# Four layer normalisations written out as one pipeline over sequences, with half of the tiles scaled by ScalarE

## The diff under test

The moments of sequence b + 1, the aggregation of sequence b and the scaling of sequence b - 1 follow each other on VectorE, in code without loops. The tiles `st` and `mv` now have a place for every sequence, so the first semaphore needs no start value and its block goes. The copy of the means goes too: the scaling reads `mv`. A new small operation forms -mean * rstd, and ScalarE scales tiles 2 and 3 of each sequence with it as its bias, while VectorE scales tiles 0 and 1.

```diff
@@ -57,39 +57,56 @@
 
     with ExitStack() as ctx:
         sb = lambda n, s, d=F32: ctx.enter_context(nc.sbuf_tensor(name + n, s, d))
-        st = sb("st", [P, 4, 6]); mv = sb("mv", [P, 4, 2]); mean = sb("mean", [P, B, 4]); ve = sb("ve", [P, B, 4]); rs = sb("rs", [P, B, 4]); mh = sb("mh", [P, 4])
-        names = "stats passed aggr eps rstd done power_set"
+        st = sb("st", [P, B, 4, 6]); mv = sb("mv", [P, B, 4, 2]); ve = sb("ve", [P, B, 4]); rs = sb("rs", [P, B, 4]); off = sb("off", [P, B, 4]); mh = sb("mh", [P, 4])
+        names = "stats aggr eps rstd offset power_set done kept"
         S = {n: ctx.enter_context(nc.semaphore(name + n)) for n in names.split()}
-        start_at_one(nc, S, "eps")
+        Xv = X[:].rearrange("p (b j) c -> p b j c", b=B)
         with nc.Block() as block:
             @block.vector
             def _(v):
-                Xv = X[:].rearrange("p (b j) c -> p b j c", b=B)
-                with v.Fori(0, B) as b:
-                    v.wait_ge(S["eps"], b + 1)
+                def moments(b):
                     for j in range(4):
-                        m = nc.vector.bn_stats(st[:, j, :], Xv[:, b, j, :])
+                        m = nc.vector.bn_stats(st[:, b, j, :], Xv[:, b, j, :])
                     m.then_inc(S["stats"], 1)
+
+                def spread(b):
                     v.wait_ge(S["stats"], b + 1)
-                    v.sem_inc(S["passed"], 1)
                     for j in range(4):
-                        m = nc.vector.bn_aggr(mv[:, j, :], st[:, j, :])
+                        m = nc.vector.bn_aggr(mv[:, b, j, :], st[:, b, j, :])
                     m.then_inc(S["aggr"], 1)
                     v.wait_ge(S["aggr"], b + 1)
-                    nc.vector.tensor_copy(mean[:, b], mv[:, :, 0])
-                    nc.vector.tensor_scalar(ve[:, b], mv[:, :, 1], 1e-5, None, ALU.add).then_inc(S["eps"], 1)
-                with v.Fori(0, B) as b:
+                    nc.vector.tensor_scalar(ve[:, b], mv[:, b, :, 1], 1e-5, None, ALU.add).then_inc(S["eps"], 1)
+
+                def normalise(b):
                     v.wait_ge(S["rstd"], b + 1)
-                    for j in range(4):
-                        m = nc.vector.tensor_scalar(XF[:, b, j + 1, :], Xv[:, b, j, :], mean[:, b, j:j + 1], rs[:, b, j:j + 1], ALU.subtract, ALU.mult)
+                    nc.vector.scalar_tensor_tensor(out=off[:, b], in0=mv[:, b, :, 0], scalar=-1.0, in1=rs[:, b], op0=ALU.mult, op1=ALU.mult).then_inc(S["offset"], 1)
+                    for j in range(2):
+                        m = nc.vector.tensor_scalar(XF[:, b, j + 1, :], Xv[:, b, j, :], mv[:, b, j, 0:1], rs[:, b, j:j + 1], ALU.subtract, ALU.mult)
                     m.then_inc(S["done"], 1)
+
+                moments(0)
+                for b in range(B):
+                    if b + 1 < B:
+                        moments(b + 1)
+                    spread(b)
+                    if b > 0:
+                        normalise(b - 1)
+                normalise(B - 1)
+
+            @block.scalar
+            def _(act):
+                for b in range(B):
+                    act.wait_ge(S["offset"], b + 1)
+                    for j in (2, 3):
+                        m = nc.scalar.activation(XF[:, b, j + 1, :], Xv[:, b, j, :], ACT.Identity, bias=off[:, b, j:j + 1], scale=rs[:, b, j:j + 1])
+                    m.then_inc(S["kept"], 1)
 
             @block.gpsimd
             def _(g):
                 nc.gpsimd.memset(mh[:], -0.5).then_inc(S["power_set"], 1)
                 g.wait_ge(S["power_set"], 1)
-                with g.Fori(0, B) as b:
-                    g.wait_ge(S["eps"], b + 2)
+                for b in range(B):
+                    g.wait_ge(S["eps"], b + 1)
                     nc.gpsimd.tensor_tensor(rs[:, b], ve[:, b], mh[:], ALU.pow).then_inc(S["rstd"], 1)
         clear(nc, S.values())
```

## The computation

```python
def _layernorm(x, axis=-1, eps=1e-05):
    m = jnp.mean(x, axis=axis, keepdims=True)
    v = jnp.var(x, axis=axis, keepdims=True)
    return (x - m) / jnp.sqrt(v + eps)

    x = L0_attn_x
    xn = _layernorm(x, axis=-1)
    x = x + _L0_attn_ref(xn, ...) + _L0_ffn_ref(xn, ...)
    xn = _layernorm(x, axis=-1)
    x = x + _L1_attn_ref(xn, ...) + _L1_ffn_ref(xn, ...)
    xn = _layernorm(x, axis=-1)
    x = x + _L2_attn_ref(xn, ...) + _L2_ffn_ref(xn, ...)
    xn = _layernorm(x, axis=-1)
    x = x + _L3_attn_ref(xn, ...) + _L3_ffn_ref(xn, ...)
    return x
```

## Baseline

| what | value |
|---|---|
| median of 3 runs | 6021.3 us (6017.14 to 6027.67) |
| time of the profiled execution | 6022.89 us |
| span of the profiled execution | 6021.1 us |
| mean granted TensorE clock | 0.882 of full speed |
| PE busy | 4849.5 us (81%) |
| VectorE (DVE) busy | 4289.3 us (71%) |
| ScalarE (ACT) busy | 2309.8 us (38%) |
| GpSimd (POOL) busy | 3103.1 us (52%) |
| instructions | 158423 |

### Profiler output for the unedited kernel

How to read it: one execution, slowest core, us unless ns; L and a number is a source line. 1 busy time by engine, 2 the same in 40 slices (tenths; PEclk the granted TensorE clock), 3 DMA queues, 4 the chain that set the end, 5 groups by cost and what they waited for, 6 DMA issues and landing times. The chain is left out here.

```text
span 6021.1 us, 158423 instructions
## 1 busy us (share of the span) xinstructions
PE 4849.5 (81%) x66776; PEld 2889.4 (48%) x66776; DVE 4289.3 (71%) x6410; ACT 2309.8 (38%) x3178; POOL 3103.1 (52%) x1871
## 2 busy tenths in 40 slices
PE   4889689988998899889988998899846866852567
PEld 2556445544554455445544554455434644631345
DVE  4455379967997799779977997799752664524995
ACT  1445345534553455345534553455310332210242
POOL 3730067736774577457745774577424224765111
PEclk8899899999999999999999999999966876765675
DMA  3000000000000000000000000000015221234000
GB/s 113 1 4 2 23 14 9 9 23 12 10 9 23 11 11 9 24 10 11 8 25 9 13 8 25 9 13 8 24 67 211 72 56 45 66 92 72 1 1 15
DMA packets 225350, 175.65 MB, mean 29 GB/s; under 512 B 128012, under 2 KB 196638, under 8 KB 223006
## 3 DMA queue, kind: packets, MB, share of 16 engines
q1 hardware_dynamic: 198526, 127.81, 7.3%
q0 software_dynamic: 25856, 34.30, 2.3%
q10 hardware_dynamic: 288, 3.34, 0.1%
HBM read 103.01 MB, written 50.96 MB: 26 GB/s over the span
## 5 line engine op out<-in xcount | busy, mean ns | idle before, releaser
L1231 POOL TENSOR_TENSOR Lrn<-Lss,Lmhalf 128x16 f32<-128x16 f32 x384 | 1119.3, 2915 | 592.8 <-DVE Lss L1147 592.8
L987 PE MATMUL LpsT<-Luw,LxsT 128*32 128x512 f32 x6144 | 824.9, 606 | 59.0 <-issue 35.2
L1237 POOL TENSOR_TENSOR Lra<-Lra,Lrn 128x1024 f32<-128x1024 f32 x384 | 730.5, 1902 | 45.5 <-POOL Lrn L1231 30.4
L1078 ACT ACTIVATE LU<-LpsT 128x512 f32<-128x512 f32 x768 | 456.4, 594 | 549.5 <-PE LpsT L987 549.2
L1143 DVE TENSOR_REDUCE Lss<-Lsq 128x16 f32<-128x1024 f32 x384 | 466.5, 1215 | 176.1 <-ACT Lsq L1074 173.8
L1249 POOL TENSOR_TENSOR Lpr<-Lpr,Lrden 128x1024 f32<-128x1024 f32 x192 | 365.2, 1902 | 286.4 <-DVE Lrden L1209 286.4
L1165 DVE TENSOR_TENSOR Lra<-Lra,Lrb 128x1024 f32<-128x1024 f32 x384 | 469.0, 1221 | 6.5
L975 PE MATMUL LpsK<-Lwqk,LxsT 128*128 128x512 f32 x768 | 400.3, 646 | 46.6 <-ACT LkT L1095 33.9
L1008 PE MATMUL LpsU<-LkT,LqT 64*32 64x64 f32 x24576 | 424.3, 219 | 0.0
L1020 PEld LDWEIGHTS LpsO<-LU,LPT 128*32 128x32 f32 x12288 | 349.1, 111 | 148.8 <-issue 116.7
L975 PE MATMUL LpsQ<-Lwqk,LxsT 128*128 128x512 f32 x768 | 390.3, 632 | 35.8 <-ACT LqT L1083 15.5
(11 more groups left out here) (596 smaller groups left out, 10018.7 us busy)
## 6 DMA issues: line engine op xcount, KB each, us to landing
Rtoep<-Kernels SPq DMA_DIRECT2D x32, 1024.0 KB
Lwqk<-L_ffn_Wqkv SPq DMA_DIRECT2D x7, 1024.0 KB, 5.2
Lxs<-XF SPq DMA_DIRECT2D x50, 128.0 KB
Lxs<-XF SPq DMA_DIRECT2D x50, 127.0 KB
LxsA<-LXA SPq DMA_DIRECT2D x48, 128.0 KB
LxsA<-LXA SPq DMA_DIRECT2D x48, 127.0 KB
BySlot<-L_ffn_c_empty SPq DMA_DIRECT2D x1, 5152.0 KB, 32.3
Cxb<-BySlot SPq DMA_DIRECT2D x16, 322.0 KB, 3.2
```

Of the source, the lines that this page charges most:

```text
L987: m = nc.tensor.matmul(psT[32 * q:32 * q + 32, :], xsT[:, par, j, 32 * n:32 * n + 32], uw[:, q, :, :], start=True, stop=True, tile_positio ...
L1078: nc.scalar.activation(U[:, j, n, :], psT[:], ACT.Copy).then_inc(S["u_copied"], 1)
L1231: nc.gpsimd.tensor_tensor(rn[:, 16 * s:16 * s + 16], ss[:, 16 * s:16 * s + 16], mhalf[:, 16 * s:16 * s + 16], ALU.pow).then_inc(S["rn_read ...
L1237: nc.gpsimd.tensor_tensor(A, A, bcast(rn[:, 16 * s:16 * s + 16], 2, LD), ALU.mult).then_inc(S[nrm], 1)
```

## Measured

Faster: a run takes 0.86% less time than it did.

The changed kernel takes 5964.91 us (median of 5 runs, 5963.61 to 5974.5) where the kernel before takes 6021.3 us. The ratio is 0.9914, with a 95% interval from 0.9903 to 0.9925: faster by 0.9%. The medians differ by 56 us; the interval of the ratio says 45 to 58 us. The time lies outside the range that was given. The profiled execution took 5970.57 us, with a span of 5968.8 us.

A forecast was written before the change was run, and what follows sets the result against it. VectorE, with its own waits, was taken to bound four serial normalisations. Each would take 8 x 2.4 + 0.8 + 0.3, about 20.3 us, saving 8.5 plus 0.4 for a block; four times 8.9 gives 6021 - 36 = 5985 us, range 5975 to 5998.

The forecast's parts named there:

- 8 x (0.34 + 0.30): VectorE's two loops, eight sequences: 0.34 us before each new pass of statistics and 0.30 us between scaling passes go.
- 8 x (0.11 + 0.15) + 0.4 - 0.8: Per normalisation: means copy 0.11 and aggregation wait 0.15 us a sequence go, start block 0.4 goes, GpSimd's 0.8 shows.
- 8 x (0.56 - 0.20) - 0.3: Two of four scalings leave VectorE, 0.56 us a sequence; the offset adds 0.2; ScalarE trails by 0.3 us at the end.
- 0.8 us for that wait: At a normalisation's last sequence, some 0.8 us of GpSimd's power show; elsewhere a pass covers its 1.01 plus 0.2 us.
- the stage is serial and all of it counts: Each normalisation is its own stage; the next stage's first matmul waits for the last scaling, so all 28.85 us count.
- the split onto ScalarE: In each sequence, two of four scalings leave VectorE, about 0.56 us; the offset adds some 0.2 us there.
- a pass of 2.4 us: VectorE's time per sequence in a normalisation after the change: 3.63 - 1.46 + 0.2, about 2.4 us.
- the old 3.63 us of a sequence: VectorE's time per sequence before the change: 2.16 us in the first loop plus 1.47 us in the second.
- the end of a normalisation: After the eight passes, some 0.8 us of GpSimd's power show and ScalarE trails by perhaps 0.3 us.
- 0.31 us for a tile on ScalarE: ScalarE's scaling in a normalisation: 0.31 us a tile, about 0.7 us a pass, so it keeps up with VectorE.
- The feared costs: Fetches holding VectorE over 10 us in each normalisation, plus ScalarE table reloads behind it: near 6040 us; slower had chance 0.02.
- 0.4 us for the block: Ahead of a normalisation, the block giving the first semaphore its start goes, saving an estimated 0.4 us.

## Afterwards

### Why the prediction was wrong

The forecast was 5985 us, between 5975 and 5998; the measured time is 5964.9 us. The direction and the place were right. The size of one term was not: what a sequence costs VectorE in straight code, 1.84 us and not 2.4.

**The cause of the measured gain.** The four normalisations are serial stages that VectorE bounds, and each became 13.6 us shorter (30.44 to 16.86 us in the second one), 54 us in all. The main part, 7.3 of the 13.6 us, came from writing the loops out. The runs divide it so, for that stage:

| step | stage, us | gain, us | the forecast had, us |
|---|---|---|---|
| kernel before | 30.44 | | |
| loops written out | 23.10 | 7.34 | 5.1 |
| next sequence's statistics ahead of the aggregation, no copy of the means, no start block | 19.56 | 3.54 | 1.7 |
| half of the tiles on ScalarE | 16.86 | 2.70 | 2.6 |

The last column regroups the forecast's terms: 8 x (0.34 + 0.30); 8 x (0.11 + 0.15) + 0.4 - 0.8; 8 x (0.56 - 0.20) - 0.3. They add up to 9.4; the forecast had 8.9, since it rounded a pass up to 2.4 us and set eight of them against the measured 28.85 us. The middle row changes three things at once, and no run takes them apart. By start times in the rows it holds 8 x 0.24 us for the wait between statistics and aggregation, about 0.1 us a sequence for a second wait (below), 8 x 0.08 for the copy and 0.33 for the block, less about 0.2 us in which the last scalings wait for GpSimd. The forecast's 0.8 us for that wait stand in the middle row; most of the measured wait came with the split.

**Right: the stage is serial and all of it counts.** The forecast took the next stage's start to wait for the last scaling. The four stages gained 54.4 us and the span 52.3 us. The rest of the kernel changed by 2.1 us.

**Right in size, by parts that cancel: the split onto ScalarE, forecast at about 2.6 us a stage.** With all tiles put back on VectorE the changed kernel took 5978.3 us, and its stage 2.70 us more. The parts were not as forecast, and cancel: a pass gained 0.44 us by it and not 0.36, and the waits for GpSimd at the end grew by some 0.4 us. With the split alone, and the loops of before kept, the stage was 3.0 us shorter and the kernel took 6013.9 us; in its first normalisation ScalarE's loop loaded the function table in each pass (eight times 1.28 us), which made that stage 6.0 us longer and took most of the gain.

**Wrong: a pass of 2.4 us; it is 1.84.** This is the step that failed, and it makes (2.4 - 1.84) x 8 = 4.5 of the missing 4.7 us. The forecast took the old 3.63 us of a sequence and subtracted the idle times and lengths of single rows. Nearly all of the 0.56 us lies in four sizes: the loops cost 0.24 us more than it had, the offset 0.12 less, the wait between statistics and aggregation 0.09 more (0.24 and not 0.15), and a wait of 0.11 us was not in it at all. Three things were missed.

- Lengths overlap. In straight code a small VectorE operation is shown with 0.16 us, but the next one starts 0.08 us after it. So the added offset cost 0.08 and not 0.2 us; four statistics take 0.78 us from start to start and not 0.87, when the next operation doesn't wait for them; two scalings take 0.51 us and not 0.60. The Trainium skill (Perfetto Trace Analysis, "Optimizing Scalar/DVE Operations") states of the fixed overhead of such an instruction that the latency in the profile is about twice the time the engine is busy with it, because the half that waits for the write's acknowledgement overlaps with the next instruction. Here 0.16 against 0.08 us for 128x4 values agrees. For a whole scaling of 128x128 values the ratio is smaller, 0.34 us shown and 0.26 us from start to start.
- A loop costs more than its idle rows. The forecast charged it 0.34 + 0.30 = 0.64 us a sequence. With the loops written out and nothing else changed, the two passes fell from 2.16 to 1.71 and from 1.47 to 1.04 us, 0.88 us. Starts in the rows place the missing 0.24 us, within 0.05: 0.11 between the aggregation and the copy of the means, 0.03 between the copy and the next operation, some 0.05 among the four scalings of a pass, and some 0.1 at the turn of the second loop, where 0.30 us of idle time stand for about 0.4 from start to start. Before the copy stands a register operation of 57 ns, which can be half of its 0.11 us; what made up the rest was not resolved. The 0.1 us at the turn fit the overlap that an engine loses when the next operation comes late: idle time counts from the end of the last one, though its successor could have started some 0.08 us earlier. No run tests this by itself.
- A wait without idle time was overlooked. With one place for the statistics of all sequences, each pass waits for the operation on the variances of the pass before. In straight code with that wait the next statistics started 0.19 us after that operation's start, and without it, in the changed kernel, 0.08 us after it, though only 0.03 us of the 0.19 were idle.

**Near: the end of a normalisation.** The wait for GpSimd's power at the end was put at 0.8 us. The rows show 0.30 us of idle time before the last sequence and 0.15 us before the one ahead of it; from start to start they cost 0.39 and 0.24, so 0.63 us. ScalarE's part trailed VectorE's by 0.39 us, where 0.3 were given. Together 1.1 us were forecast, and 15.90 - 8 x 1.84 = 1.2 us were measured.

**Wrong without effect: 0.31 us for a tile on ScalarE.** It shows 0.486 us, 0.88 for two and 0.39 each for 16 in a row. The row used as its price was of an operation without one scale and one bias per partition. With 0.88 us in a pass of 1.84 ScalarE still has 0.96 us to spare. The Trainium skill (ScalarE: Activation LUTs, "What ACT_TABLE_LOAD costs") gives 186 ns + 0.833 ns for each column, about 93 ns more for each pointer operand, and an overlap of some 93 ns between neighbours: an estimate of 479 ns for 128 columns and two pointers, 386 ns apart. The trace agrees with both: 486 ns shown, and 16 in a row of 478 ns each took 6.26 us, which puts their starts 385 ns apart.

**The feared costs did not come.** The forecast named slower fetches of straight code and reloads of ScalarE's table as ways to a smaller gain. Straight code was not fetched more slowly: inside a pass VectorE has no gap over 0.03 us. ScalarE's table loads are as many as before, 53; the first one moved into the first normalisation, where it lies beside VectorE's first statistics.

**What the new order is worth.** With all scalings moved behind all moments the kernel took 5963.8 us, like the changed kernel, and a normalisation 16.5 instead of 15.9 us. What both kernels share is that the next sequence's statistics come ahead of an aggregation, so that it no longer waits for the statistics just before it: from four statistics to the next operation it took 1.02 us from start to start, and takes 0.78. By the rows that is 1.9 us a stage, and the part of the order that matters.

### What to carry to other kernels

Where an engine works through many operations of 0.1 to 0.3 us with semaphores between them, count its time from start to start and not by lengths, and count a loop's register operations as well as its branch: writing out eight passes of each of two loops took 28.85 to 21.8 us here, more than moving half of the scalings to an idle engine. Put independent work behind an operation whose result the same engine waits for; once that wait is covered, a finer interleaving brought only 0.6 us a stage. Where work moves to ScalarE inside a loop, look whether its table load stands in the loop too: here it cost 1.28 us in each of eight passes.

### What the runs showed beyond that

- Over all passes of `n1` a loop with semaphore waits cost VectorE 0.44 us a pass with ten operations in it (2.14 to 1.71 us) and 0.45 us with four (1.48 to 1.04 us), so in these two the cost did not go by the number of operations.
- ScalarE's loop of two tiles had only 0.16 us of idle time a pass, and kept up with VectorE's 1.04 us where no table load stood in it.
- GpSimd's power on 128x4 values takes 1.01 us, and 1.10 us where VectorE and ScalarE scale tiles beside it (1.03 beside VectorE's scalings alone). It was hidden but for the end of the kernels that put the scalings between the moments: 0.63 us in the changed kernel, and about 0.2 us with all tiles on VectorE.
- The small block that set a semaphore ahead of a normalisation cost 0.33 us: in `n1` the statistics started 0.94 us after the sum on `X` in the kernel before, 0.65 us after it with the loops written out, and 0.32 us after it with the block gone too. The first 0.29 us belong to the loops; the forecast had 0.4 us for the block.
